# A token stage in another order: three groups ahead with joint inverse roots, later groups behind the last head's sums

## The edit

Three groups instead of two (LEAD) get their products during the last heads, and their statistics and one joint inverse root on VectorE. Ranks, and the turns and uses of all groups but the first, come behind the last head's sums on TensorE, in a list written out by hand, and VectorE's loop becomes a list of turns, most of which do one or two of the three tasks. Group 5 is divided by VectorE instead of GpSimd, and the first group's transposed tile is copied by VectorE instead of ScalarE. The small buffers of the statistics become four deep. Of `turn_of`, which replaces the body of the old loop, only the new text is shown.

```diff
-LEAD = 2
+LEAD = 3
...
             def project(n):
-                if n < groups - 2:
+                if n < groups - 3:
                     pe.wait_ge(s_aT, n + 1)
                 else:
-                    pe.wait_ge(s_aT_last, n - (groups - 2) + 1)
+                    pe.wait_ge(s_aT_last, n - (groups - 3) + 1)
...
             def between(at, p):
 
+                if (at, p) == (N - 3, 3):
+                    project(0)
                 if (at, p) == (N - 2, 0):
-                    project(0)
-                if (at, p) == (N - 2, 2):
                     project(1)
+                if (at, p) == (N - 2, 1):
+                    project(2)
                 if (at, p) == (N - 1, 0):
                     turn(0)
-                if (at, p) == (N - 1, 1):
-                    project(2)
                 if (at, p) == (N - 1, 2):
                     use(0)
-                if (at, p) == (N - 1, 3):
-                    turn(1)
...
             steps(pe, step, -2, N + 1)
-            for t in range(0, groups):
-                if is_group(t + 1) and t + 1 >= LEAD:
-                    turn(t + 1)
-                if t == 3:
-                    spread(groups - 2)
-                    spread(groups - 1)
-                if is_group(t + 3):
-                    project(t + 3)
-                if is_group(t + 1):
-                    use(t + 1)
-                rank(t)
+            rank(0)
+            turn(1)
+            use(1)
+            turn(2)
+            rank(1)
+            project(3)
+            use(2)
+            rank(2)
+            project(4)
+            turn(3)
+            use(3)
+            project(5)
+            rank(3)
+            turn(4)
+            use(4)
+            spread(6)
+            spread(7)
+            rank(4)
+            turn(5)
+            use(5)
+            project(6)
+            rank(5)
+            project(7)
+            turn(6)
+            use(6)
+            turn(7)
+            rank(6)
+            use(7)
+            rank(7)
...
             def divide_last(n):
-                if n % 2 == 0:
-                    dve.wait_ge(g.s_num_in[B - 1], 16)
+                b, c = n // 2, slice(n % 2 * HALF, (n % 2 + 1) * HALF)
+                dve.wait_ge(g.s_num_in[b], 16)
                 dve.wait_ge(s_o, n - 1)
-                dve.wait_ge(s_spread, n % 2 + 1)
-                nc.vector.tensor_tensor(aT[:, n % 2, :], g.num[:, (B - 1) % 2, n % 2 * HALF:(n % 2 + 1) * HALF],
-                                        psD[n % 2][:], ALU.mult).then_inc(s_aT_last, 1)
+                if b < B - 1:
+                    dve.wait_ge(g.s_each[b], 16)
+                    each = g.each[:, b % 2, c]
+                else:
+                    dve.wait_ge(s_spread, n % 2 + 1)
+                    each = psD[n % 2][:]
+                nc.vector.tensor_tensor(aT[:, n % 2, :], g.num[:, b % 2, c], each, ALU.mult)\
+                    .then_inc(s_aT_last, 1)
...
-                nc.vector.tensor_scalar(half_var[:], var[:, s, :], -0.5, None, ALU.mult)
+            def inverse_roots():
+
...
+                first, of = rstd[:, 0:LEAD, :], var[:, 0:LEAD, :]
+                nc.vector.tensor_scalar(bits[:], of.bitcast(I32), 1, None, ALU.logical_shift_right)
+                nc.vector.tensor_scalar(half_var[:], of, -0.5, None, ALU.mult)
                 dve.drain()
-                nc.vector.tensor_scalar(rstd[:, s, :].bitcast(I32), bits[:], -1.0, float(0x5f3759df),
+                nc.vector.tensor_scalar(first.bitcast(I32), bits[:], -1.0, float(0x5f3759df),
                                         ALU.mult, ALU.add)
                 for _ in range(3):
...
-            for t in range(-2, groups + 1):
-                turned, fresh, ahead = t + 1, t + 2, t + 3
-                choose = is_group(t)
-                place = is_group(t - 1)
-                s, o = t % 2, (t + 1) % 2
-                if is_group(turned) and turned < LEAD:
-                    normalise(turned)
-                if choose:
...
+            def turn_of(choose=None, place=None, fresh=None):
+
+                if choose is not None:
+                    s, o = choose % 2, (choose + 1) % 2
+                    dve.wait_ge(s_used, choose + 1)
                     nc.vector.tensor_tensor(
                         logit[:, s], psL[s][:, 0:4 * E].rearrange("p (j e) -> p j e", e=E),
                         g.br[:].unsqueeze(1).to_broadcast([P, 4, E]), ALU.add)
+                    dve.drain()
                     nc.vector.tensor_reduce(best[:, s], logit[:, s], AX.X, ALU.max)
+                if fresh is not None:
                     new_x(fresh)
                 dve.drain()
+                if choose is not None:
                     nc.vector.tensor_tensor(eq[:, s], logit[:, s],
                                             best[:, s].unsqueeze(2).to_broadcast([P, 4, E]), ALU.is_equal)
+                if fresh is not None:
+                    statistics(fresh)
+                if place is not None:
+                    w = place % 2
+                    dve.wait_ge(s_rank, place + 1)
+                    nc.vector.tensor_tensor(row[:, w], hot[:, w, :, 1:5].rearrange("p e j -> p j e"),
+                                            psL[w][:, 4 * E:8 * E].rearrange("p (j e) -> p j e", e=E),
                                             ALU.mult).then_inc(s_read, 1)
                 dve.drain()
+                if place is not None:
+                    nc.vector.tensor_reduce(posf[:, w], row[:, w], AX.X, ALU.add)
+                if choose is not None:
                     nc.vector.tensor_tensor(eq[:, s], eq[:, s], iota, ALU.mult)
+                if fresh is not None:
+                    moments(fresh)
                 dve.drain()
+                if place is not None:
+                    nc.vector.tensor_copy(g.pos[:, 4 * place:4 * place + 4], posf[:, w]).then_inc(s_pos, 1)
+                if fresh is not None:
+                    variance(fresh)
+                if choose is not None:
                     nc.vector.tensor_reduce(pick[:, s], eq[:, s], AX.X, ALU.min)
                     dve.drain()
                     nc.vector.tensor_tensor(hot[:, s, :, 1:5].rearrange("p e j -> p j e"), iota,
                                             pick[:, s].unsqueeze(2).to_broadcast([P, 4, E]), ALU.is_equal)
 
+                    nc.vector.tensor_copy(hot[:, s, :, 0], upto[:, o, :, 4] if choose else
                                           g.const[:, C_BASE:C_BASE + E])
                     dve.drain()
                     nc.vector.tensor_tensor_scan(
                         upto[:, s].rearrange("p e j -> p (e j)"), g.const[:, C_CARRY:C_CARRY + 5 * E],
                         hot[:, s].rearrange("p e j -> p (e j)"), 0.0, ALU.mult, ALU.add)\
                         .then_inc(s_upto, 1)
+                if fresh is not None:
+                    v = fresh % 4
+                    dve.wait_ge(s_std, fresh + 1 - LEAD)
+                    nc.vector.reciprocal(rstd[:, v, :], std[:, v, :])
                     dve.drain()
+                    nc.vector.scalar_tensor_tensor(out=less[:, v, :], in0=mv[:, v, :, 0], scalar=-1.0,
+                                                   in1=rstd[:, v, :], op0=ALU.mult, op1=ALU.mult)\
                         .then_inc(s_rs, 1)
+                dve.drain()
+
+            steps(dve, step, -2, N - 2)
+            new_x(0)
+            step(N - 2, 2, N - 2, 0)
+            dve.drain()
+            statistics(0)
+            for n in range(1, LEAD):
+                new_x(n)
+                dve.drain()
+                statistics(n)
+            dve.drain()
+            for n in range(LEAD):
+                moments(n)
+            dve.drain()
+            for n in range(LEAD):
+                variance(n)
+            dve.drain()
+            inverse_roots()
+            normalise(0)
+            normalise(1)
+            dve.wait_ge(s_tp, 1)
+            nc.vector.tensor_copy(xT[:, 0, :], psT).then_inc(s_xT, 1)
+            normalise(2)
+            turn_of(choose=0)
+            turn_of(place=0)
+            turn_of(choose=1)
+            turn_of(place=1)
+            turn_of(fresh=3)
+            divide_last(5)
+            turn_of(choose=2)
+            turn_of(place=2, fresh=4)
+            turn_of(choose=3, fresh=5)
+            turn_of(place=3)
+            turn_of(choose=4)
+            reciprocals(3)
+            turn_of(place=4)
+            divide_last(6)
+            divide_last(7)
+            turn_of(choose=5)
+            turn_of(place=5, fresh=6)
+            turn_of(fresh=7)
+            turn_of(choose=6)
+            turn_of(place=6, choose=7)
+            turn_of(place=7)
             plan_tiles(nc, dve, g, plan)
...
             def between(at, p):
 
-                if (at, p) == (N - 1, 1):
-                    turned(0)
                 if (at, p) == (N, 3):
-                    turned(1)
                     nc.scalar.activation(warm[:], g.const[0:1, 0:1], ACT.Sqrt)
 
```

(97 more changed lines are left out.)

## The program it belongs to

```python
def _L0_attn_ref(x, w_qkv, w_proj, b_proj):
    ...
    attn = jnp.einsum('bhid,bhjd->bhij', q, k) * scale
    attn = attn + phi_bias(L)[None, None]
    attn = jax.nn.softmax(attn, axis=-1)
    out = jnp.einsum('bhij,bhjd->bhid', attn, v)
    out = jnp.transpose(out, (0, 2, 1, 3)).reshape(B, L, D)
    return out @ w_proj + b_proj

def _L0_ffn_ref(x, router_w, router_b, w1, b1, w2, b2):
    logits = jnp.einsum('bsd,de->bse', x, router_w) + router_b
    probs = jax.nn.softmax(logits, axis=-1)
    top1 = jnp.argmax(probs, axis=-1)
    out = jnp.zeros_like(x)
    for i in range(E):
        h = jnp.einsum('bsd,df->bsf', x, w1[i]) + b1[i]
        a, g = jnp.split(h, 2, axis=-1)
        y = jnp.einsum('bsh,hd->bsd', a * jax.nn.sigmoid(g), w2[i]) + b2[i]
        out = out + jnp.where((top1 == i)[..., None], y, 0.0)
    return out
x = x + 0.5 * _L0_ffn_ref(_layernorm(x, axis=-1), ...)
x = x + _L0_attn_ref(_layernorm(x, axis=-1), ...)
x = x + 0.5 * _L0_ffn_ref(_layernorm(x, axis=-1), ...)
```

## Where the time went without the edit

| | |
|---|---|
| median of 3 runs | 1081.65 us (1080.8 to 1081.72) |
| profiled execution, its own time | 1080.11 us |
| its span | 1078.3 us |
| busy share: PE, DVE, ACT, POOL | 90%, 85%, 67%, 34% |
| mean granted TensorE clock | 0.964 of full |

### One profiled run, no edit

One profiled execution on the slowest core, in us unless ns is written; L12 is line 12 of the kernel. 1 busy time (PEld: TensorE's weight loads), 2 busy tenths in 40 slices (PEclk: granted clock), 3 DMA queues, 4 the chain that ended last, 5 costly groups with the idle time before them and its releaser, 6 DMA issues. The chain is left out here.

```text
span 1078.3 us, 36156 instructions
## 1 busy us (share of the span) xinstructions
PE 971.5 (90%) x11666; PEld 541.6 (50%) x11667; DVE 911.9 (85%) x1795; ACT 726.7 (67%) x1573; POOL 367.3 (34%) x481
## 2 busy tenths in 40 slices
PE   5569996868999999999999999999999998749998
PEld 4559996532333333333333333333333335649997
DVE  6748885669999999999999999999999987648886
ACT  1034443646888888888888888888888876324443
POOL 2723433212323323323323323323323334734343
PEclk9999998887999999999999999999999999669999
DMA  9722221772522222222222222222222442922221
GB/s 305 278 75 65 68 66 57 219 247 61 137 78 73 57 76 72 57 76 72 57 76 72 57 76 72 57 76 72 57 76 72 104 109 68 363 79 71 66 64 33
DMA packets 83933, 105.65 MB, mean 98 GB/s; under 512 B 15835, under 2 KB 67041, under 8 KB 83344
## 3 DMA queue, kind: packets, MB, share of 16 engines
q1 hardware_dynamic: 78320, 92.46, 29.4%
q0 software_dynamic: 5568, 12.63, 3.7%
HBM read 74.14 MB, written 35.50 MB: 102 GB/s over the span
## 5 line engine op out<-in xcount | busy, mean ns | idle before, releaser
L1159 DVE TENSOR_REDUCE nmax<-psS 128x1 f32<-128x1024 f32 x512 | 601.5, 1218 | 36.6 <-PE psS L1003 30.7
L1295 ACT ACTIVATE big<-psE 128x512 f32<-128x512 f32 x1024 | 553.3, 598 | 91.7 <-PE psE L988 89.0
L988 PE MATMUL psE<-qop,kop 122*32 122x512 bf16 x4096 | 317.7, 384 | 5.2 <-ACT big L1295 3.3
L1365 POOL TENSOR_TENSOR big<-big,const 128x512 f32<-128x512 f32 x128 | 162.6, 1270 | 441.9 <-ACT big L1295 441.9
L1023 PE MATMUL psV<-big,vst 128*9 128x256 f32 x4096 | 265.6, 379 | 1.3
L1003 PE MATMUL psS<-maxop 32*128 32x512 bf16 x1024 | 176.7, 392 | 22.0 <-DVE nmax L1159 13.5
L1023 PEld LDWEIGHTS psV<-big,vst 128*9 128x9 f32 x4096 | 101.8, 90 | 116.5 <-issue 12.8
L988 PEld LDWEIGHTS psE<-qop,kop 122*32 122x32 bf16 x4096 | 90.2, 95 | 130.9 <-ACT big L1295 59.2
L1003 PEld LDWEIGHTS psS<-maxop 32*128 32x128 bf16 x1024 | 48.1, 91 | 182.4 <-issue 107.7
L736 ACT ACTIVATE sigb<-psGb,w1sb 128x128 f32<-128x128 f32 x156 | 44.5, 368 | 61.2 <-PE psGb L648 61.2
L736 ACT ACTIVATE siga<-psGa,w1sa 128x128 f32<-128x128 f32 x156 | 44.5, 368 | 61.0 <-PE psGa L648 61.0
(11 more groups left out here) (190 smaller groups left out, 910.1 us busy)
## 6 DMA issues: line engine op xcount, KB each, us to landing
maxop<-qk_parts SPq DMA_DIRECT2D x256, 64.0 KB, 1.9
qop<-qk_parts SPq DMA_DIRECT2D x64, 144.0 KB
kop<-qk_parts SPq DMA_DIRECT2D x64, 144.0 KB
weighted_sums<-osum SPq DMA_DIRECT2D x64, 128.0 KB
qk_parts<-big SPq DMA_DIRECT2D x16, 384.0 KB, 3.2
xsa<-sorted_a SPq DMA_DIRECT2D x39, 128.5 KB, 2.1
xsb<-sorted_b SPq DMA_DIRECT2D x39, 128.5 KB, 2.1
w1a<-in_w SPq DMA_DIRECT2D x1, 4128.0 KB, 17.5
```

What stands on the lines that cost most here:

```text
L988: last = nc.tensor.matmul(psE[BANK[turn]][32 * c:32 * c + 32, :], kop[b][0:TROWS, lo:lo + 32], qop[b][0:TROWS, half * HALF:(half + 1) * HALF],
L1159: nc.vector.tensor_reduce(nmax[r % 2][:, qt:qt + 1], psS[n % 2][:], AX.XY, ALU.max, negate=True).then_inc(s_max, 1)
L1295: nc.scalar.activation(prob[r % 2][:, lo:lo + HALF], psE[BANK[16 * (r % NBUF) + n]][:], ACT.Exp).then_inc(s_exp, 1)
L1365: nc.gpsimd.tensor_tensor(dst, dst, diag[:, 4 * h:4 * h + 4, :], ALU.mult).then_inc(s_diag, 1)
```

## Timing with the edit

Change in run time: +1.5%.

The changed kernel takes 1098.92 us (median of 8 runs, 1097.34 to 1099.7) against 1081.94 us for the kernel before on the same chip (8 runs, 1080.8 to 1083.62). The ratio is 1.0154, 95% interval 1.0143 to 1.0165: slower by 1.5%, about 17 us. The profiled execution of the kernel before, at 1080.11 us, is shorter than any of its 8 runs, so the two profiled executions lie 19.1 us apart and the medians 17.0.

A forecast was written before the change was run, and what follows sets the result against it. GpSimd's scatter was taken to set the end: position 6 at 957, then eight scatters, 10.1 us, with 0.4 to start, gave 967.5 against 952.7, 14 to 15 us later. Predicted 1095.5 us, range 1087 to 1101.

The forecast's parts named there:

- The end is set by the scatter: After the last head: GpSimd scatters 32 tiles, one every 1.26 us; only first start and gaps from late positions move the end.
- The early start of about 4 us is lost at group 2: GpSimd's scatter: first near 907.3, groups 0 and 1 out by 917.4, but group 2's position only at 921.5 to 922.5.
- Rank 4 near 936.5: TensorE behind the last sums: rank 4 was put near 936.5, the start of the added durations for groups 5 to 7.
- The chain from rank 4 to position 6, 20.5 us: Groups 5 to 7, TensorE at 1.2 GHz: turns, copies, uses, choices and rank 6 bring group 6's position at 957.
- the same chain at 2.4 GHz: Chain to position 6 with TensorE at 2.4 GHz: position 6 at 951, end 8.5 us later than before.
- Little is won or lost before the last sums: Stretch before the last head's sums: only about 0.5 us won or lost.
- The way to the other side: Chains overlap more, scatter runs from 907.3 without gaps to 947.8: 4.9 us saved, 1076.8 us; faster given 0.06.

## Review

### Why the prediction was right, and where it missed

The forecast was 1095.5 us, 13.9 above the kernel before, within 1087 to 1101. Measured were 1098.92, 17.0 above. The direction and the main mechanism held; two terms of the sum were too small, and the clock was not where the forecast had it. The main cause is the order of the last token stage behind the last head's sums: with VectorE's turns taken apart and TensorE's products behind its ranks, the positions come too late for GpSimd's scatter of the tiles, which then idles 23.9 us between scatters instead of 1.3. With the interleaved order put back and all the rest of the change kept, the kernel took 1083.17 us, a ratio of 1.0017 to the kernel before instead of 1.0154, although its clock from 905 to 945 was 0.65 and so hardly above the changed kernel's 0.62.

*The end is set by the scatter.* Right. 32 scatters, one every 1.26 us, start at 907.84 instead of 911.05 and have 22.5 us more of gaps; the two numbers give 19.3 us, and the profiled executions differ by 19.1 (the medians by 17.0).

*The early start of about 4 us is lost at group 2.* Right as a mechanism, but the time to position 2 was 1.6 to 2.6 us too small. The first scatter was expected near 907.3 and came at 907.84. Position 2 was expected at 921.5 to 922.5 and was written at 924.1. The forecast takes the half clock only for groups 5 to 7, from rows that begin at 926, while the granted clock of the changed kernel was 0.50 already from 915 to 925 (0.95 in the kernel before). Product 4 took 2.06 us where the same product takes 1.1 at full clock. With idle matmuls that held the clock at 0.83 from 915 to 925, position 2 was written at 923.1, so the clock is about one of these microseconds or a little more; what the rest is stays open.

*Rank 4 near 936.5.* Wrong by 5 to 6 us, the largest miss. It began at 941.6 and was done at 942.2, where the next term of the sum starts. Ahead of it TensorE makes the two spreads of the last batch's reciprocals (the copies that the last two divisions read), which wait for VectorE until 938.0 and then took 3.78 us at half clock. The choice of group 4 had been ready since 936.85:

```profile
936.61 0.24 DVE L1288 TENSOR_TENSOR_SCAN upto_last<-const,hot_last 128x40 f32<-128x40 f32 x1
937.01 0.95 DVE L1181 RECIPROCAL rec<-den 128x128 f32<-128x128 f32 x1 [0.16 <-issue]
...
938.01 3.78 PE L1113 MATMUL psE<-rec,const 128*128 128x128 f32 x16 [3.11 <-DVE rec L1181]
941.59 0.44 PE L1080 MATMUL psS<-hot_last,const 128*128 128x32 f32 x2
```

The forecast gives no working for 936.5 and names neither the reciprocals nor the spreads; they are some 4.7 of the microseconds missed. With both moved ahead of rank 3, position 4 came 3.7 us earlier.

*The chain from rank 4 to position 6, 20.5 us.* Nearly right as a sum, in part by luck: it was 19.6 us, from 942.2 to 961.8. The forecast counted all of TensorE's steps at half clock, but the clock was full from about 942 to 949 and half only behind it, so turn and router product of group 5 took 0.64 and 1.06 us and not 1.11 and 1.88. Rank 4 came 5.7 us late, the chain made up 0.9 of it, and the last scatter ended at 971.9 and not at 967.5. That the last joint turn has to wait for group 7's router product before it writes position 6 was right too: rank 6 was done at 958.6, the position at 961.8. With that turn split the step from position 5 to 6 fell from 12.4 to 10.0 us, but the time of the kernel did not change measurably (ratio 1.0151), so its price in the whole is open.

The forecast's figures for the same chain at 2.4 GHz, position 6 at 951 and an end 8.5 us later, do not follow from its sum. TensorE's steps in the sum are 8.9 us (twice 1.11 and 1.88, 1.0 and 1.9); full clock would save about 4 of them, which gives 953, and even from 951 the end would be 8.8 us later.

*Little is won or lost before the last sums.* Right as to the moment: the forecast said 0.5 us, and the last sums were done 0.5 us later, at 905.6. But from the last reduction of scores to the last sums it was 28.4 us instead of 27.4. Three groups had their products during the last heads in the kernel before too; new are their earlier places and the third group's statistics and root. TensorE waits 0.55 us for the last reductions, since the first product comes earlier, and 1.06 us for the first normalised group, which now waits for the joint roots of three:

```profile
877.32 1.13 PE L1052 MATMUL psS<-wproj,aT 128*128 128x128 f32 x8 [0.55 <-DVE nmax L1175]
...
893.26 0.66 PE L1061 MATMUL psS<-const,rows 128*128 128x128 f32 x4 [1.06 <-DVE rows L1205]
```

*The way to the other side, a scatter without gaps and 4.9 us saved,* did not come about in any kernel that was run. Even with the interleaved turns back, position 1 came 3.4 us behind its rank in the joint turn, and the scatter had 7.8 us of gaps.

*What the order's cost is made of.* One run stands between the two orders: with the interleaved turns back and only the products put behind the ranks, instead of ahead of the next group's router product, the ratio was 1.0091. So about 8 us come from that step. The other 7 or so come from the turns taken apart and from products that the change puts later still, and are not separated. The low clock is a smaller part: idle matmuls that kept the clock at 0.96 instead of 0.62 from 905 to 945 brought the changed kernel to a ratio of 1.0113, 4.4 us back by the ratios, with 2 to 7 possible. The other 12 us stay at nearly full clock, in a stretch in which the kernel before had 0.72.

The added matmuls alone raised the clock: the same program order had 0.62 with 24.8 us of matmuls in 40 and 0.96 with 32.4. Busy time by itself does not tell the clock, though. With the interleaved turns back TensorE was busy 31.6 us of the 40 and had 0.65, and a matmul also takes longer at half clock. The Trainium skill's page "TensorE: Matmul & The Clock Gate", section "What's actually happening", has as its rule that the throttled state is the default and activity releases it. The trace agrees as far as the added matmuls go, 0.62 to 0.96.

### What to carry to other kernels

Where a queue that must run through sets the end (here 32 scatters of 1.26 us), write down when each item must be ready and when it will be: an item that comes earlier is worth nothing if the next ones are not earlier too. On an engine with a fixed order, do not put work whose inputs are ready behind a wait for a long chain of another engine: the products of the later groups, each of 1 to 2 us, cost about 8 us together when they were put behind the ranks. Do not take the clock of a stretch from the old trace: from 915 to 925 it was 0.95 in the kernel before and 0.50 in the changed one. List every piece of work that a hand-written order puts ahead of a step on the chain: the largest miss here was two spreads and a reciprocal that the sum did not name. The Trainium skill's page "Perfetto Trace Analysis", section "Optimization Strategy", advises to look for the gaps on the engine that matters in the stretch and for the semaphore that ends them; here GpSimd's gaps, all ended by the positions, less its earlier start, gave the difference between the two profiled executions to 0.2 us.

### What the hardware showed that I had not expected

The granted clock went up in the middle of a stretch of half clock, behind one burst: the spreads ran at half clock for 3.78 us without a pause, and the next product took 1.14 us instead of 2.05. A second kernel with the same order up to there shows the same (3.79 us, then 1.14). With that burst moved to an earlier place the three steps of the next group behind it took 2.2 us more. So moving work off the path can be paid for by the steps behind it. By the ratios about 1.2 us of an expected 2.1 to 3.6 came back in the kernel's time, within the noise.
